# Node stages of a two-layer graph network written out, with row loads ahead, part of an addition moved from TensorE to VectorE, and a scatter without its bounds check

## The chip, the cores and the metric

One core of one Trainium2 chip runs the whole program. The metric is device time in microseconds (us) of one launch, the median of several runs; less is better.

## The reference

100,000 nodes carry 64 scalars and 32 vectors of 3 components (160 floats). 25,000 edges, sorted by `dst`, carry small attributes. Two message-passing layers run one after the other, each ending in a residual sum and a layer norm over the 160 columns:

```python
edge_index = jnp.stack([src, dst])
x = _layernorm(x + _L0_gnn_ref(x, edge_attr_3, edge_attr_64, ..., edge_index))
x = _layernorm(x + _L1_gnn_ref(x, node_vec1, edge_attr_4, edge_attr_8, ..., src, dst))
```

Layer 0, cut to its shape: `w = relu(edge_feature @ W_fc1) @ W_fc2`; `xs, xv = (s @ W_nl0)[dst], (v @ W_nl1)[dst]`; five products of `w`, `xs`, `xv` and the edge direction; `agg = segment_sum(tp, src)`; `out = agg @ W_out + x @ W_skip`; then SiLU on the scalars and a sigmoid gate on the vectors. Layer 1 has the same shape without the gate: messages gathered by `src`, summed by `dst`, and `out = cos(angle) * (x @ W_sc) + sin(angle) * (agg @ W2)`, where `angle` comes from `agg @ W3`.

## The kernel before

The output matmuls of a layer are applied to the messages of each edge, so that the table which is summed has 192 columns (layer 0) or 161 (layer 1). Each layer has an **edge stage** and a **node stage**, so there are four stages in a row.

*Edge stage* (`pe_edges`, `act_edges`, `dve_edges`, `pool_edges`, `sync_edges`). 98 pairs of 128-edge tiles, two pairs to a quad, 49 quads, all written out. GpSimd (POOL) gathers each tile's node rows with an indirect DMA (L454, 128 rows of 644 B), TensorE, ScalarE and VectorE make the messages, TensorE adds up messages of equal node within a quad (L659), ScalarE copies the result into one of 17 slots of `acc` (L783), and POOL adds the quad's 4 tiles to the table `sums` in HBM with 4 indirect DMAs that accumulate (L467). Before the scatters of quad q it waits until all those of quad q-1 have landed. POOL works in the order: next gathers (one pair per quad in layer 0 after 56 pairs ahead, two per quad in layer 1 after 8 ahead), then the scatters of the quad. SyncE (SP) meanwhile loads the edge inputs, and in layer 0 also zeroes both tables (32 DMAs of 2376 KB before the first scatter may start, then 3 DMAs of 483 KB per quad, each three released by the landing of a quad's scatters).

*Node stage* (`sync_nodes`, `pe_nodes`, `act_nodes`, `dve_nodes0`/`dve_nodes1`, `pool_nodes0`/`pool_nodes1`). 196 groups of 512 nodes, each [128 partitions x 4 x columns]. `run_turns` runs a few groups written out, then a hardware loop whose body is 16 groups, then the rest written out. Per group: SP loads the node rows x (322 KB, L397) and the sums (384 or 322 KB, L401), both counted by one semaphore `loaded`; TensorE transposes x (8 transposes, L718, L719) into `xt_psum`; ScalarE copies that to SBUF (L835); TensorE makes the skip products, 8 matmuls of fp32 (L733, L734). In layer 0 it first adds the vector columns of the sums into the same PSUM tile by an identity matmul, two tiles at a time, 128x192 (L731, twice a group). VectorE in layer 0, per group: the gate product (L1020), the statistics of the group before (L997), the scalar part of sums plus product (L1034), mean and variance (L1007), shift (L1045) and variance plus eps (L1054). ScalarE in layer 0, per group: tanh (L825), SiLU (L828), the copy (L835), and the four norm activations (L850). POOL: inverse root (L485) and residual sum (L500). SP then stores the group (L407).

The `o_psum` and `xt_psum` tiles are double buffers, as most small tiles; x and y have rings of 16 and 8. Between the stages TensorE waits for the last scatter and then runs 4 idle products (`pe_warm`, L743), and SP issues no node load before the last scatter has landed.

Of the kernel before, what the change touches and what calls it, by code (L numbers as in the profile page):

```python
# [18 lines left out]
P = 128  # L19
N_NODES, N_EDGES = 100000, 25000  # L20
S, V = 64, 32
V3 = 3 * V
# [9 lines left out]
OUT0 = 96 + V3  # L32
OUT1 = D + 1
EPS = 1e-5
WARM_PRODUCTS = 4


def chunks(words, least, most_words):
# [59 lines left out]

def run_turns(engine, total, unroll, lead, tail, body):

    first = unroll * -(-4 // unroll)
    last = (total - lead) // unroll * unroll
    for s in range(-lead, first):
        body(Turn(0, s, unroll, total))
    with engine.Fori(first // unroll, last // unroll) as i:
        for s in range(unroll):
            body(Turn(i, s, unroll, total))
    for s in range(last, total + tail):
        body(Turn(0, s, unroll, total))


def build_gnn(nc, t_in, out):
# [11 lines left out]
    with ctx:  # L124
# [165 lines left out]
        by_cos = [sb("by_cos%d" % b, [P, BATCH, J]) for b in range(2)]  # L290
        by_sin = [sb("by_sin%d" % b, [P, BATCH, J]) for b in range(2)]

        node_loaded, node_stored = ring("node_loaded", RING), ring("node_stored", RING)

        def served(L, t):

# [3 lines left out]
        def node_layer(k):  # L300
            L = Layer(k)
            L.sums_w = OUT0 if k == 0 else OUT1
            L.x_dram = t_in["x_rows"] if k == 0 else x1_rows
            L.sums = sums0 if k == 0 else sums1
            L.out_w = ROW if k == 0 else D
            L.out_dram = x1_rows if k == 0 else out
            n = lambda x: "%s_n%d" % (x, k)

            L.x = [node_x[:, b, :, :] for b in range(RING)]
            L.agg_slots = RING // 2 if k == 0 else RING  # L310
            L.agg_flat = [node_sums[:, b * J * L.sums_w:(b + 1) * J * L.sums_w] for b in range(L.agg_slots)]
            L.agg = [t.rearrange("p (j w) -> p j w", w=L.sums_w) for t in L.agg_flat]
            L.agg_ring = node_sums[:, 0:L.agg_slots * J * L.sums_w].rearrange("p (b j w) -> p b j w", j=J, w=L.sums_w)
            L.loaded, L.stored = node_loaded, node_stored
# [62 lines left out]
        def zero_after(sp, q):  # L377

            first = ZERO1_PER_QUAD * q
            if first < ZERO_DMAS[1]:  # L380
                sp.wait_ge(layers[0].scattered, 64 * (q + 1))
                for i in range(first, min(first + ZERO1_PER_QUAD, ZERO_DMAS[1])):
                    zero_part(sp, 1, i)

        def sync_nodes(sp, L):
            lead = 8 if L.k == 0 else 14

            def turn(s):
                t = s.plus(lead)
                if t.exists:  # L390
                    b, a = t.slot(RING), t.slot(L.agg_slots)
                    if t.back(RING):
                        if L.k == 0:
                            sp.wait_ge(L.stored[b], 16 * served(L, t.plus(-RING)))
                        else:
                            sp.wait_ge(L.y_ready, t.n - RING + 1)
                    sp.dma_start(L.x[b].rearrange("p j w -> p (j w)"), group(L.x_dram, t, ROW)).then_inc(L.loaded[b], 16)  # L397
                    if L.k == 0 and t.back(L.agg_slots):
                        sp.wait_ge(L.t_ready, t.n - L.agg_slots + 1)
                        sp.wait_ge(L.o_done, t.n - L.agg_slots + 1)  # L400
                    sp.dma_start(L.agg_flat[a], group(L.sums, t, L.sums_w)).then_inc(L.loaded[b], 16)  # L401
                t = s.plus(-3)
                if t.exists:
                    b = t.slot(RING)
                    sp.wait_ge(L.norm_ready, t.n + 1)
                    res = L.x[b] if L.k == 0 else node_y[t.slot(Y_RING)][:, :, :]
                    sp.dma_start(group(L.out_dram, t, L.out_w), res.rearrange("p j w -> p (j w)")).then_inc(L.stored[b], 16)  # L407

            run_turns(sp, GROUPS, RING, lead, 3, turn)
# [7 lines left out]
        def _(sp):  # L417
# [8 lines left out]
            for a in range(2):  # L426
                sp.dma_start(fc1[0][a * S:(a + 1) * S, a, S:2 * S], t_in["fc1_0"]).then_inc(s_setup, 16)
            sync_edges(sp, layers[0])
            sp.wait_ge(layers[0].scattered, 64 * QUADS)
            sync_nodes(sp, nodes[0])  # L430
            sync_edges(sp, layers[1])
            sp.wait_ge(layers[1].scattered, 64 * QUADS)
            sync_nodes(sp, nodes[1])
            wait_stored(sp, nodes[1])
# [4 lines left out]
        def pool_edges(pool, L):  # L439
# [18 lines left out]
            def scatter(q):  # L458
                pool.wait_ge(L.acc_ready, 2 * q + 2)
                pool.wait_ge(L.sidx_ready, q + 1)  # L460
                if q >= 1:
                    pool.wait_ge(L.scattered, 64 * q)
                else:
                    for n, zeroed in enumerate(s_zeroed[L.k]):
                        pool.wait_ge(zeroed, 16 * len(range(n, ZERO_DMAS[L.k], len(s_zeroed[L.k]))))
                for pos, tile in enumerate(ACC_ORDER):
                    gp.indirect_dma_start(  # L467
                        L.sums, bass.IndirectOffsetOnAxis(ap=L.sidx[:, 4 * q + tile:4 * q + tile + 1], axis=0),
                        L.acc[q % ACC_SLOTS][:, pos, :], None, bounds_check=TABLE - 1, oob_is_err=True, compute_op=ALU.add,
                    ).then_inc(L.scattered, 16)  # L470

            done = 0
# [14 lines left out]
        def pool_nodes0(pool, L):  # L487
            gp = nc.gpsimd

            def turn(s):  # L490
# [3 lines left out]
                t = s  # L494
                if t.exists:
                    b, b16 = t.slot(Y_RING), t.slot(RING)
                    wait_apart(pool, L.loaded[b16], 32 * served(L, t))
# [14 lines left out]
        def pool_nodes1(pool, L):  # L512
# [6 lines left out]
            def angles(t, h, stage):  # L519
# [4 lines left out]
                parts = [part[:, n, 0:g, :] for n in range(3)]  # L524
                if stage == 0:
                    for n in range(g):
                        wait_apart(pool, L.loaded[b + n], 32 * served(L, t.plus(n)))
# [174 lines left out]
        def pe_nodes(pe, L):  # L702
# [6 lines left out]
            def turn(s):  # L709
                t = s.plus(2)  # L710
                if t.exists:
                    b, b16 = t.slot(2), t.slot(RING)
                    xt, x = xt_psum[b], L.x[b16]
                    pe.wait_ge(L.loaded[b16], 32 * served(L, t))
# [7 lines left out]
                if t.exists:  # L722
                    b, a = t.slot(2), t.slot(L.agg_slots)
                    o, xT = o_psum[b], node_xT[b]
                    pe.wait_ge(L.xt_ready, t.n + 1)
                    if t.back(2):
                        pe.wait_ge(L.gated_ready if L.k == 0 else L.y_ready, t.n - 1)
                    for h in range(2):
                        two = slice(2 * h, 2 * h + 2)
                        if L.k == 0:  # L730
                            mm(o[:, two, 96:192], ident[:, :], L.agg[a][:, two, 96:192], start=True, stop=False)  # L731
                        for j in (2 * h, 2 * h + 1):
                            mm(o[:, j, 0:so], xT[:, j * P:(j + 1) * P], ws[:, 0:so], start=L.k == 1, stop=L.k == 1)  # L733
                            last = mm(o[:, j, so:so + V3], xT[:, (J + j) * P:(J + j + 1) * P], wv[:, :], start=L.k == 1, stop=L.k == 1 or j % 2 == 1)  # L734
                    last.then_inc(L.o_done, 1)

            run_turns(pe, GROUPS, RING, 4, 3, turn)

        def pe_warm(pe, L):

            pe.wait_ge(L.scattered, 64 * QUADS)
            for _ in range(WARM_PRODUCTS):
                nc.tensor.matmul(bank[0], ident[:, :], earlier[:, :], start=True, stop=True)  # L743

        @block.tensor
        def _(pe):
# [2 lines left out]
            pe.wait_ge(s_zeros, 1)  # L749
            for k in range(2):  # L750
                pe_edges(pe, layers[k])
                pe_warm(pe, layers[k])
                pe_nodes(pe, nodes[k])


# [254 lines left out]
        def dve_nodes0(dve, L):  # L1010
            v = nc.vector

            def turn(s):
# [13 lines left out]
                t = s.plus(1)  # L1027
                if t.exists:
                    b, a = t.slot(2), t.slot(L.agg_slots)
                    dve.wait_ge(L.loaded[t.slot(RING)], 32 * served(L, t))  # L1030
                    dve.wait_ge(L.o_done, t.n + 1)
                    if t.back(2):
                        dve.wait_ge(L.silu_ready, t.n - 1)
                    v.tensor_tensor(node_t[b][:, :, :], o_psum[b][:, :, 0:96], L.agg[a][:, :, 0:96], ALU.add).then_inc(L.t_ready, 1)  # L1034
                t = s.plus(-1)
                if t.exists:
# [153 lines left out]
```

## Time and profile before

| | |
|---|---|
| median of 3 runs | 2827.9 us (2826.0 to 2829.99) |
| the profiled execution: its time / its span | 2809.47 us / 2807.7 us |
| TensorE, VectorE, ScalarE, GpSimd busy | 87%, 74%, 64%, 75% of the span |
| edge stage of layer 0 | 0 to 829 us; scatters from 252 us |
| node stage of layer 0 | 829 to about 1509 us |
| edge stage of layer 1 | about 1511 to 2164 us |
| node stage of layer 1 | 2164 to 2807 us |

No engine is the limit over the whole span: the shares are means over four stages, so the profile is read stage by stage. A row of a timeline is "start us, us, engine line op, tiles, count [idle before it <- what ended the idle time]". In the chain of waits, "issue" is time in which an engine waited for nothing that the profile shows.

### The profile page before, as it was taken

The numbers are of one execution on the slowest core, as the hardware profiler recorded it, in microseconds if no ns is written. First come the engines' busy times: TensorE is split into PE (matmuls) and PEld (weight loads), VectorE is DVE, ScalarE is ACT, GpSimd is POOL, SyncE is SP. The second block draws the span as 40 slices with busy tenths as digits, with TensorE's granted clock in tenths as the row PEclk, the third lists the DMA queues.
The fourth block names the chain that finished last, engine by engine and source line by source line (L and its number), as shares of the span: only waits on it lengthen the run. The fifth ranks groups of instructions, "written<-read, shape, count | busy, mean of one in ns | idle before, by whom it ended". The sixth has DMA issues, their size and how long they took to land.

```text
span 2807.7 us, 65541 instructions
## 1 busy us (share of the span) xinstructions
PE 2437.4 (87%) x18244; PEld 2317.2 (83%) x18244; DVE 2080.1 (74%) x9067; ACT 1785.5 (64%) x4087; POOL 2110.6 (75%) x2139
## 2 busy tenths in 40 slices
PE   5899999876729999999997988988886799999997
PEld 5889999765629999999996878888885788888886
DVE  5777888644408888887886766766663899999998
ACT  3444555322209999998996444444442799999998
POOL 7843777887757777776775888888885788888988
PEclk9999999988769999999998999999998999999999
DMA  9997898878969999999993444444444999999994
GB/s 361 412 413 227 182 228 203 199 151 191 224 128 325 315 315 302 317 316 309 301 313 118 74 74 72 77 72 75 73 70 90 318 318 320 315 315 315 316 318 172
DMA packets 324752, 648.07 MB, mean 231 GB/s; under 512 B 41265, under 2 KB 146737, under 8 KB 316337
## 3 DMA queue, kind: packets, MB, share of 16 engines
q1 hardware_dynamic: 248144, 576.92, 60.4%
q0 software_dynamic: 75264, 67.79, 16.6%
q8 instruction: 81, 1.33, 0.2%
q14 instruction: 143, 1.16, 0.1%
q10 hardware_dynamic: 1120, 0.88, 0.1%
HBM read 338.00 MB, written 307.42 MB: 230 GB/s over the span
## 4 chain that ended last, share of the span: by engine, by line
PE 53%; issue 17%; POOL 11%; DMA 7%; DVE 6%; ACT 4%; POOLq 1%; SPq 0%; DVEq 0%; ACTq 0%
PE wide L659 8%; PE wide L636 6%; PE wide L734 6%; PE wide L733 5%; PE wide L731 4%; PE wide L683 4%; DMA hid<-in_hidden_in 3%; PE wide L680 3%; ACT arena L850 3%; PE wide L669 3%; POOL sums L467 3%; POOL arena L454 3%; DMA sums<-arena,sidx 3%; PE wide L646 3%; PE wide L718 3%
## 5 line engine op out<-in xcount | busy, mean ns | idle before, releaser
L467 POOL DMA_INDIRECT sums<-arena,sidx x392 | 638.5, 1629 | 272.4 <-issue 186.0
L850 ACT ACTIVATE arena<-arena,node_shift,node_rstd 128x160 f32<-128x160 f32 x1568 | 684.7, 510 | 13.7 <-POOL node_shift L593 10.7
L733 PE MATMUL wide<-w_skip_s,same 128*128 128x96 f32 (+1 forms) x3136 | 584.3, 268 | 59.8 <-DVE arena L1080 59.5
L734 PE MATMUL wide<-w_skip_v,same 128*128 128x96 f32 x3136 | 629.1, 282 | 0.0
L733 PEld LDWEIGHTS wide<-w_skip_s,same 128*128 128x128 f32 x3136 | 495.8, 192 | 99.7 <-issue 99.2
L485 POOL TENSOR_TENSOR node_rstd<-node_varp,minus_half 128x4 f32<-128x4 f32 x392 | 398.5, 1017 | 203.9 <-DVE node_varp L1054 154.1
L734 PEld LDWEIGHTS wide<-w_skip_v,same 128*128 128x128 f32 x3136 | 478.0, 193 | 0.0
L835 ACT ACTIVATE same<-wide 128x1024 f32<-128x1024 f32 x392 | 393.5, 1004 | 83.3 <-PE wide L719 83.3
L767 ACT ACTIVATE wx<-wide 128x896 f32<-128x896 f32 (+1 forms) x196 | 164.4, 839 | 398.0 <-PE wide L637 394.3
L997 DVE BATCH_NORM_STATS2 node_stats<-arena 128x6 f32<-128x160 f32 x1568 | 390.4, 311 | 0.1
L718 PE MATMUL wide<-ident,arena 128*128 128x128 f32 x1568 | 364.3, 273 | 1.2 <-DMA arena<-sums 1.2
L719 PE MATMUL wide<-ident,arena 128*128 128x128 f32 x1568 | 364.2, 273 | 0.0
L659 PE MATMUL wide<-msg,same 128*128 128x192 f32 (+1 forms) x1960 | 326.7, 313 | 3.1 <-DVE msg L981 2.0
L500 POOL TENSOR_TENSOR arena<-arena 128x640 f32<-128x640 f32 x196 | 281.5, 1436 | 46.6 <-DVE arena L1020 31.1
L669 PE MATMUL wide<-hid,w_fc 128*128 128x128 f32 x784 | 133.6, 296 | 206.0 <-issue 146.6
L669 PEld LDWEIGHTS wide<-hid,w_fc 128*128 128x128 f32 x784 | 113.1, 201 | 224.8 <-issue 205.8
L659 PEld LDWEIGHTS wide<-msg,same 128*128 128x128 f32 x1960 | 294.2, 190 | 4.2 <-DVE msg L981 2.6
L1069 DVE SCALAR_TENSOR_TENSOR wide<-wide,by_cos,arena 128x160 f32<-128x160 f32 x784 | 242.6, 376 | 54.7 <-POOL by_cos L564 53.8
L636 PE MATMUL wide<-w_fc_in_s,hsT 128*128 128x288 f32 (+1 forms) x784 | 265.1, 421 | 4.5 <-ACT xvT L795 4.5
L454 POOL DMA_INDIRECT arena<-in_x_rows,dst_cols x196 | 208.0, 1061 | 58.0 <-issue 57.6
L587 POOL TENSOR_TENSOR arena<-arena,by_sin 128x640 f32<-128x640 f32 x196 | 245.9, 1255 | 5.2
L454 POOL DMA_INDIRECT arena<-x_rows,src_cols x196 | 197.1, 1005 | 65.3 <-issue 55.2
(112 smaller groups left out, 5297.9 us busy)
## 6 DMA issues: line engine op xcount, KB each, us to landing
sums<-zeros SPq DMA_DIRECT2D x32, 2376.0 KB, 22.0
arena<-sums SPq DMA_DIRECT2D x196, 384.0 KB, 5.1
sums<-zeros SPq DMA_DIRECT2D x132, 483.0 KB
arena<-in_x_rows SPq DMA_DIRECT2D x196, 322.0 KB, 4.2
x_rows<-arena SPq DMA_DIRECT2D x196, 322.0 KB, 3.9
arena<-x_rows SPq DMA_DIRECT2D x196, 322.0 KB, 3.6
arena<-sums SPq DMA_DIRECT2D x196, 322.0 KB, 4.7
out_rows<-arena SPq DMA_DIRECT2D x196, 320.0 KB, 3.3
```

Of the source, the lines that this page charges most:

```text
L454: gp.indirect_dma_start(L.got[b][:, a, :], None, L.rows, bass.IndirectOffsetOnAxis(ap=L.gather_key[:, 2 * n + a:2 * n + a + 1], axis=0)).t ...
L467: gp.indirect_dma_start(L.sums, bass.IndirectOffsetOnAxis(ap=L.sidx[:, 4 * q + tile:4 * q + tile + 1], axis=0), L.acc[q % ACC_SLOTS][:, po ...
L485: nc.gpsimd.tensor_tensor(node_rstd[b][:, :], node_varp[b][:, :], minus_half[:, 0:J], ALU.pow).then_inc(L.rstd_ready, 1)
L636: mm(pWX[:, a, 0:end], edge_hsT[t % 2][:, a * TILE:(a + 1) * TILE], fc2_in_s[:, :], start=True, stop=True)
L659: last = mm(C[:, pos, :], same[:, at:at + TILE], msg[:, a, :], start=a == tile, stop=a == 3)
L718: nc.tensor.transpose(xt[:, j * P:(j + 1) * P], x[:, j, 0:P], ident[:, :])
L719: last = nc.tensor.transpose(xt[:, (J + j) * P:(J + j + 1) * P], x[:, j, D - P:D], ident[:, :])
L733: mm(o[:, j, 0:so], xT[:, j * P:(j + 1) * P], ws[:, 0:so], start=L.k == 1, stop=L.k == 1)
L734: last = mm(o[:, j, so:so + V3], xT[:, (J + j) * P:(J + j + 1) * P], wv[:, :], start=L.k == 1, stop=L.k == 1 or j % 2 == 1)
L835: f(node_xT[b][:, :], xt_psum[b][:, 0:XT], ACT.Copy).then_inc(L.xt_ready, 1)
L850: last = f(res[:, j, :], y[:, j, :], ACT.Identity, bias=node_shift[b][:, j:j + 1], scale=node_rstd[b][:, j:j + 1])
L997: last = nc.vector.bn_stats(node_stats[:, j, :], node_y[t.slot(Y_RING)][:, j, :])
```

## The change

1. `run_turns` has no loop any more: all 196 groups of both node stages are written out on every engine.
2. The semaphore `loaded` becomes `x_loaded` and `sums_loaded`. The first 8 (layer 0) or 14 (layer 1) groups' x rows are loaded by `load_x_ahead`, which runs before the wait for the last scatter, once the edge stage has read its gathered rows.
3. `pe_warm` is replaced by `pe_free`, which waits for the edge stage's readers and writers of PSUM and not for the last scatter.
4. In layer 0 the identity matmul (L731) stays for tiles 0 and 1 of a group; for tiles 2 and 3 VectorE adds the sums in place in PSUM.
5. The scatter loses `bounds_check=TABLE - 1, oob_is_err=True`.

ScalarE's four norm activations per group stay as they are.

```diff
 def run_turns(engine, total, unroll, lead, tail, body):
-    first = unroll * -(-4 // unroll)
-    last = (total - lead) // unroll * unroll
-    for s in range(-lead, first):
-        body(Turn(0, s, unroll, total))
-    with engine.Fori(first // unroll, last // unroll) as i:
-        for s in range(unroll):
-            body(Turn(i, s, unroll, total))
-    for s in range(last, total + tail):
+    for s in range(-lead, total + tail):
         body(Turn(0, s, unroll, total))
...
+        def load_x(sp, L, t):
+            b = t.slot(RING)
+            sp.dma_start(L.x[b].rearrange("p j w -> p (j w)"), group(L.x_dram, t, ROW)).then_inc(L.x_loaded[b], 16)
+
+        def load_x_ahead(sp, L):
+            for n in range(AHEAD[L.k]):
+                load_x(sp, L, Turn(0, n, RING, GROUPS))
...
-                    sp.dma_start(L.x[b].rearrange("p j w -> p (j w)"), group(L.x_dram, t, ROW)).then_inc(L.loaded[b], 16)
+                    if t.back(lead):
+                        load_x(sp, L, t)
...
-                    sp.dma_start(L.agg_flat[a], group(L.sums, t, L.sums_w)).then_inc(L.loaded[b], 16)
+                    sp.dma_start(L.agg_flat[a], group(L.sums, t, L.sums_w)).then_inc(L.sums_loaded[b], 16)
...
             sync_edges(sp, layers[0])
+            sp.wait_ge(layers[0].features_up, PAIRS)
+            load_x_ahead(sp, nodes[0])
             sp.wait_ge(layers[0].scattered, 64 * QUADS)
             sync_nodes(sp, nodes[0])
             sync_edges(sp, layers[1])
+            sp.wait_ge(layers[1].features_up, PAIRS)
+            sp.wait_ge(layers[1].geo_ready, PAIRS)
+            wait_stored(sp, nodes[0])
+            load_x_ahead(sp, nodes[1])
             sp.wait_ge(layers[1].scattered, 64 * QUADS)
...
-                        L.acc[q % ACC_SLOTS][:, pos, :], None, bounds_check=TABLE - 1, oob_is_err=True, compute_op=ALU.add,
+                        L.acc[q % ACC_SLOTS][:, pos, :], None, compute_op=ALU.add,
...
                     for h in range(2):
                         two = slice(2 * h, 2 * h + 2)
-                        if L.k == 0:
+                        summed = L.k == 0 and h == 0
+                        if summed:
                             mm(o[:, two, 96:192], ident[:, :], L.agg[a][:, two, 96:192], start=True, stop=False)
...
+                    two = o_psum[b][:, 2:4, 96:192]
+                    v.tensor_tensor(two, two, L.agg[a][:, 2:4, 96:192], ALU.add)
                     v.tensor_tensor(node_t[b][:, :, :], o_psum[b][:, :, 0:96], L.agg[a][:, :, 0:96], ALU.add).then_inc(L.t_ready, 1)
```

## Rows read from the trace of the kernel before

**Rows 1.** Windows view: busy time of each engine, TensorE clock, DMA share, rate.

```profile
core 0: us, PE busy (x) PEld busy (x) DVE busy (x) ACT busy (x) POOL busy (x), PEclk, DMA share, GB/s
252.00:524.00 272.00, 272.00 (x1921) 262.60 (x1920) 219.96 (x796) 139.01 (x306) 209.02 (x134) 1.00 0.83 191
...
757.00:830.00 73.00, 19.16 (x105) 17.63 (x106) 8.88 (x32) 5.52 (x12) 45.12 (x29) 0.64 0.57 102
...
840.00:1490.00 650.00, 635.25 (x5386) 633.17 (x5385) 527.57 (x2861) 600.32 (x1335) 464.26 (x382) 1.00 0.91 309
...
1515.00:2125.00 610.00, 538.00 (x3603) 502.84 (x3604) 421.24 (x1719) 258.30 (x572) 484.25 (x373) 0.96 0.45 73
...
2190.00:2790.00 600.00, 552.06 (x4609) 512.76 (x4608) 590.83 (x2495) 568.34 (x1383) 536.20 (x909) 1.00 0.89 303
```

**Rows 2.** Timeline of POOL, layer 0's edges: first scatters of two quads.

```profile
650.18 1.63 POOL L467 DMA_INDIRECT sums<-arena,sidx  x1 [0.30 <-issue]
...
660.37 1.63 POOL L467 DMA_INDIRECT sums<-arena,sidx  x1 [0.30 <-issue]
```

**Rows 3.** Timeline of POOL, layer 1's edges: first scatters of two quads.

```profile
1595.60 1.62 POOL L467 DMA_INDIRECT sums<-arena,sidx  x1 [0.30 <-issue]
...
1608.45 1.62 POOL L467 DMA_INDIRECT sums<-arena,sidx  x1 [0.30 <-issue]
```

**Rows 4.** Source view of L467 and L454: duration ns min/median/max, first and last start.

```profile
L467 POOL DMA_INDIRECT sums<-arena,sidx x392: 1548/1582/2608, 252.4 to 2161.1; - x196
...
L454 POOL DMA_INDIRECT arena<-x_rows,src_cols x196: 942/1000/1241, 1511.2 to 2124.3; - x196
```

**Rows 5.** Chain of waits: a quad's last scatter from issue to landing.

```profile
692.43 8.36 DMA sums<-arena,sidx
...
2131.22 3.39 DMA sums<-arena,sidx
```

**Rows 6.** Timeline of PE, layer 1's first pairs: the first product of two pairs.

```profile
1544.59 0.70 PE L636 MATMUL wide<-w_fc_in_s,hsT 128*128 128x256 f32 x2
...
1549.96 0.70 PE L636 MATMUL wide<-w_fc_in_s,hsT 128*128 128x256 f32 x2
```

**Rows 7.** Chain of waits in layer 0's node stage: groups, and a turn of the loop.

```profile
1119.53 0.33 PE wide L731 x2
...
1120.72 0.35 PE wide L731 x2
...
1122.81 0.33 PE wide L731 x2
...
1162.76 3.23 issue
```

**Rows 8.** Timeline of ACT, the same stage, just after a turn of the loop.

```profile
1113.99 0.31 ACT L825 ACTIVATE node_gate<-msg 128x128 f32<-128x128 f32 x1 [2.90 <-DVE msg L1034]
...
1117.06 0.30 ACT L825 ACTIVATE node_gate<-msg 128x128 f32<-128x128 f32 x1
```

**Rows 9.** Timeline of DVE, the same stage and place.

```profile
1114.69 0.55 DVE L1020 SCALAR_TENSOR_TENSOR arena<-node_gate,wide 128x384 f32<-128x384 f32 x1
...
1117.48 0.55 DVE L1020 SCALAR_TENSOR_TENSOR arena<-node_gate,wide 128x384 f32<-128x384 f32 x1
```

**Rows 10.** Groups of instructions, 252 to 524 us: busy us, mean ns.

```profile
L976 DVE TENSOR_TENSOR outer<-wide,unit 128x192 f32<-128x192 f32 x44 | 15.7, 358 | 47.2 <-PE wide L683 45.2 <-issue 2.0
```

**Rows 11.** Timeline of PE, start of layer 0's node stage.

```profile
829.22 5.14 PE L743 MATMUL wide<-earlier,ident 128*128 128x512 f32 x8 [47.61 <-DMA sums<-arena,sidx]
...
837.36 0.49 PE L731 MATMUL wide<-arena,ident 128*128 128x192 f32 x2
```

**Rows 12.** Timeline of SP, start of layer 1's node stage.

```profile
2164.52 0.35 SPq L397 DMA_DIRECT2D arena<-x_rows  x1
```

**Rows 13.** Chain of waits, the same start: eighth group's sums from issue to landing.

```profile
2172.37 9.14 DMA arena<-sums
```

**Rows 14.** DMA view, 252 to 524 us: instruction queue, packets, MB, share.

```profile
q8 instruction: 16, 0.26, 0.4%
```

More of the change, by code:

```diff
@@ L34 @@
 EPS = 1e-5
-WARM_PRODUCTS = 4
 def chunks(words, least, most_words):
@@ L291, in build_gnn @@
         by_sin = [sb("by_sin%d" % b, [P, BATCH, J]) for b in range(2)]
-        node_loaded, node_stored = ring("node_loaded", RING), ring("node_stored", RING)
+        x_loaded, sums_loaded, node_stored = ring("x_loaded", RING), ring("sums_loaded", RING), ring("node_stored", RING)
+        AHEAD = (8, 14)
         def served(L, t):
@@ L313, in node_layer @@
             L.agg_ring = node_sums[:, 0:L.agg_slots * J * L.sums_w].rearrange("p (b j w) -> p b j w", j=J, w=L.sums_w)
-            L.loaded, L.stored = node_loaded, node_stored
+            L.x_loaded, L.sums_loaded, L.stored = x_loaded, sums_loaded, node_stored
             L.xt_done, L.xt_ready, L.o_done = sem(n("xt_done")), sem(n("xt_ready")), sem(n("o_done"))
@@ L383, in zero_after @@
                     zero_part(sp, 1, i)
+        def load_x(sp, L, t):
[4 more added lines that the diff above has]
+                load_x(sp, L, Turn(0, n, RING, GROUPS))
         def sync_nodes(sp, L):
-            lead = 8 if L.k == 0 else 14
+            lead = AHEAD[L.k]
             def turn(s):
@@ L496, in turn @@
                     b, b16 = t.slot(Y_RING), t.slot(RING)
-                    wait_apart(pool, L.loaded[b16], 32 * served(L, t))
+                    wait_apart(pool, L.x_loaded[b16], 16 * served(L, t))
                     pool.wait_ge(L.silu_ready, t.n + 1)
@@ L526, in angles @@
                     for n in range(g):
-                        wait_apart(pool, L.loaded[b + n], 32 * served(L, t.plus(n)))
+                        wait_apart(pool, L.x_loaded[b + n], 16 * served(L, t.plus(n)))
+                        wait_apart(pool, L.sums_loaded[b + n], 16 * served(L, t.plus(n)))
                     gp.tensor_tensor(raw, L.agg_ring[:, b:b + g, :, 0], node_x[:, b:b + g, :, D], ALU.mult).then_inc(L.angle_step, 1)
@@ L713, in turn @@
                     xt, x = xt_psum[b], L.x[b16]
-                    pe.wait_ge(L.loaded[b16], 32 * served(L, t))
+                    pe.wait_ge(L.x_loaded[b16], 16 * served(L, t))
                     if t.back(2):
@@ L725, in turn @@
                     pe.wait_ge(L.xt_ready, t.n + 1)
+                    if L.k == 0:
+                        wait_apart(pe, L.sums_loaded[t.slot(RING)], 16 * served(L, t))
                     if t.back(2):
@@ L729, in turn, with pe_free @@
                         two = slice(2 * h, 2 * h + 2)
-                        if L.k == 0:
+                        summed = L.k == 0 and h == 0
+                        if summed:
                             mm(o[:, two, 96:192], ident[:, :], L.agg[a][:, two, 96:192], start=True, stop=False)
                         for j in (2 * h, 2 * h + 1):
-                            mm(o[:, j, 0:so], xT[:, j * P:(j + 1) * P], ws[:, 0:so], start=L.k == 1, stop=L.k == 1)
-                            last = mm(o[:, j, so:so + V3], xT[:, (J + j) * P:(J + j + 1) * P], wv[:, :], start=L.k == 1, stop=L.k == 1 or j % 2 == 1)
+                            mm(o[:, j, 0:so], xT[:, j * P:(j + 1) * P], ws[:, 0:so], start=not summed, stop=not summed)
+                            last = mm(o[:, j, so:so + V3], xT[:, (J + j) * P:(J + j + 1) * P], wv[:, :], start=not summed, stop=not summed or j % 2 == 1)
                     last.then_inc(L.o_done, 1)
             run_turns(pe, GROUPS, RING, 4, 3, turn)
[L739 to L743, printed above, removed]
+        def pe_free(pe, L):
+            pe.wait_ge(L.pt_ready, PAIRS)
+            pe.wait_ge(L.x_ready, PAIRS)
+            pe.wait_ge(L.lhs_ready, PAIRS)
+            pe.wait_ge(L.acc_ready, 2 * QUADS)
+            pe.wait_ge(L.msg_ready, PAIRS)
         @block.tensor
@@ L751, in _ @@
                 pe_edges(pe, layers[k])
-                pe_warm(pe, layers[k])
+                pe_free(pe, layers[k])
                 pe_nodes(pe, nodes[k])
@@ L1029, in turn @@
                     b, a = t.slot(2), t.slot(L.agg_slots)
-                    dve.wait_ge(L.loaded[t.slot(RING)], 32 * served(L, t))
+                    dve.wait_ge(L.sums_loaded[t.slot(RING)], 16 * served(L, t))
                     dve.wait_ge(L.o_done, t.n + 1)
```

## The prediction

> **What bounds the kernel now.** I read the windows view first, one window per stage, because the page's shares are means over four stages with different limits [rows 1]; then the timelines of the engine that each stage points to, then the chain of waits for what stands between.
>
> *Edges, layer 0.* From 252 to 524 us TensorE is busy for all 272 us, but the stage does not end with TensorE: from 757 to 830 us it does 19 us of work in 73 us [rows 1]. What ends the stage is POOL. The first scatters of neighbouring quads stand 10.2 us apart where POOL never waits, with gaps of only 0.30 us of issue [rows 2], and a quad that waits for the landing of the one before takes longer: from its last scatter's issue to landing it is 8.36 us beside the zeroing DMAs and 3.39 us where the queues are quiet [rows 5]. From the first scatter at 252.4 us [rows 4] to the last landing at 829.2 us (the warm products of TensorE start on it [rows 11]) the 49 quads take 577 us, 11.8 us each.
>
> *Edges, layer 1.* Quads stand 12.85 us apart on POOL, again with 0.30 us gaps [rows 3]: four scatters of 1.58 us and four gathers of 1.00 us [rows 4], each with 0.30 us of issue, are 12.7 us. TensorE alone would be faster: before POOL became late its pairs stood 5.37 us apart [rows 6], which is 10.74 us a quad.
>
> *Nodes, layer 0.* TensorE is busy 635 of 650 us for 192 groups, 3.385 us a group [rows 1]. Inside the loop a group is 3.28 us [rows 7], back to back. A turn of the loop shows 3.23 us of issue [rows 7], of which the buffers win back about half: 16 x (3.385 - 3.28) = 1.7 us a turn is lost. The others are close behind. ScalarE without a wait needs 3.07 us a group [rows 8], VectorE 2.79 us [rows 9], and the DMA engines are at a share of 0.91 [rows 1], so 0.91 x 3.385 = 3.08 us a group if they could be filled wholly.
>
> *Nodes, layer 1.* VectorE is busy 590.83 of 600 us [rows 1], so 3.125 us a group of which 3.08 us are work.
>
> **The change, part by part.** The sums are made against the profiled execution (2809.5 us, span 2807.7 us, so 1.8 us around it), which is 18.4 us, or 0.65%, below the median of the runs; the same difference is then taken from the median.
>
> *The scatter without bounds.* 392 scatters, 1.582 us each against 1.000 us for a gather of the same number of rows, which has no bounds check [rows 4]. The scatter differs in two things, the check and the accumulating write, and no row separates them. So one scatter gets cheaper by 0 (all of the excess is the accumulation; nothing in the code is added, so not below) to 0.58 us (all of it is the check). I take the middle, 0.29 us: each of the two nearest rows, the scatter itself and the gather, differs from the new scatter in one feature. In layer 0 POOL's own row is the limit of a quad, or POOL's row up to the fourth issue plus a landing, and both get shorter by the four scatters: 49 x 4 x 0.29 = 57 us. Gathers keep TensorE waiting there, and 10.6 us a pair and quad is still above its 6.2 us (44 pairs in 272 us [rows 10]), so nothing else takes over. In layer 1 POOL is the limit from about 1583 to 2125 us, 42 quads of 12.85 us [rows 3], then 4 quads of scatters alone: 46 x 1.16 = 53 us. The new quad, 11.7 us, still lies above TensorE's 10.74 us.
>
> *x rows ahead.* They are issued when the last gathered rows have been read, beside the last scatters. 14 loads of 322 KB in layer 1, 8 in layer 0. Queued behind them on SP are only the sums' loads. The price is one quad's landing at 8.36 instead of 3.39 us [rows 5], 5 us in each layer, between 0 and twice that. This is what the Trainium skill (DMA: Bandwidth & Descriptors, "Issuing engines are not separate DMA queues") would have one expect: transfers run on the same 16 DMA engines and interleave, whichever engine started them, so a load ahead is not free because another queue issued it. By that rule and these rows the 5 us stay in; if queues were separate the sum would be 10 us lower.
> What it gives: in layer 1 the eighth group's sums, which POOL's first batch needs, land 17.0 us after SP's first load of the stage [rows 12, 13], behind 15 other loads. With half the bytes it is half, 8 us gained, less 1 us for a cold start of TensorE: 7 us. In layer 0 the first sums product comes 8.1 us after the last landing [rows 11]; half of that is saved, less 2 us because the warm products are gone and the granted clock before them was 0.64 [rows 1]: 2 us. The other waits of the new semaphores name the same DMAs as before and cost nothing; POOL's batch has 8 more waits, all long satisfied but the first.
>
> *The identity matmul.* TensorE loses one L731 a group. It occupies 0.35 us of the chain [rows 7], and behind it a weight load that it covered shows again for some 0.03 us: 3.28 - 0.32 = 2.96 us. VectorE gets one addition of 128x192 from PSUM; the nearest row is 0.358 us, a product of the same size that reads PSUM [rows 10], of which some 0.09 us overlap the next instruction (in its timeline starts stand that much closer than durations): 2.79 + 0.27 = 3.06, at most 3.15 us. Queued behind the new instruction are L1034, and with it ScalarE's tanh and the gate product, on which TensorE's reuse of `o_psum` waits; with two buffers that loop has two groups' time (over 6 us) for about 4 us of work.
>
> *Loops written out.* All engines lose the turns. With the matmul gone, what is late next in layer 0 is four things close together: ScalarE 3.07, DMA 3.08, VectorE 3.06, TensorE 2.96 us. Four engines that close, each waiting for another in order, do not run at the highest of the four; I take 3.12 us, between 3.07 (ScalarE never waits) and 3.28 us (TensorE's old group, loop gone): 192 x (3.385 - 3.12) = 51 us, 20 to 60. In layer 1: 192 x (3.125 - 3.08) = 9 us, 0 to 9.
>
> **Sum:** (57 - 5) + (53 - 5) + 51 + 9 + 7 + 2 = 169 us. Profiled execution 2640 us, median 2827.9 - 169 = 2659 us.
>
> **The rivals.**
>
> *The check costs nothing.* The scatter stays at 1.58 us, since all its excess is the accumulation. For it: the accumulating DMA has to read its row too. Against: the check is one comparison for each of 128 rows, which could be 0.58 us. Then -10 + 69 = 59 us: 2769 us.
>
> *The check is all of the excess.* Scatters at 1.00 us. Layer 0 gains 49 x 4 x 0.58 - 5 = 109 us; in layer 1 TensorE takes over at 10.74 us, 46 x 2.11 = 97 us, and its tail is no longer POOL's, so the loads ahead cost nothing. With 69 us of the nodes: 275 us, 2553 us. For it: scatter durations do not differ between rows of 768 and 644 B (the minimum, 1.548 us, is near the median [rows 4]), so it is not the bytes.
>
> *A wait takes the matmul's place.* The chain o_psum, L1034, tanh, gate is now longer by the addition, and DMA has little room; node groups of layer 0 stay at 3.28 us. Against: two buffers, as above. 192 x 0.16 = 31 us less gain: 2690 us.
>
> *Slower: fetching the written-out stages.* Node instructions no longer come from a loop's body. From 252 to 524 us, written out already, TensorE runs 3841 matmuls and weight loads while 16 packets of an instruction queue move [rows 1, 14], some 240 records for each; the node stages have 19988 such records [rows 1], so 83 packets. If each stopped TensorE as a turn of the loop does, 3.23 us [rows 7], that were 268 us: 2659 + 268 = 2927 us. It decides from 169 / 83 = 2.0 us a packet. Against: in that window TensorE is busy 272.00 of 272 us with the DMA share at 0.83, so its packets cost nothing; the node stages have 0.91.
> The Trainium skill (Runtime: NRT & Kernel Launch, "Instruction fetch mechanics") says that a straight program is streamed ahead by the sequencer and that a taken branch breaks this. The turn's 3.23 us agree with the second half; by the first half this rival gets nothing. No stage here streams beside a DMA share above 0.9 with loads in both directions, so I leave it a small chance.
>
> **How the numbers follow.** Middle case 0.37; no gain from the bounds 0.27; whole gain 0.26; layer 0's nodes stay 0.07; slower 0.03. The likeliest gives 2659 us, and its own range is 2625 to 2700 us (0.2 to 0.37 us a scatter, 3.07 to 3.2 us a group). The range for 8 in 10 must take in both ends of the bounds: 2545 to 2775 us. About 0.2%, 6 us, is what a measurement of this kernel can tell from no change; all cases but the last lie far beyond: faster 0.96, same 0.01, slower 0.03.
>
> **What the changed profile would show.** The scatter's mean duration, 1.29 us by the middle case, 1.0 or 1.58 by the rivals, and the distance of quads in layer 1, 11.7 us against 10.74 or 12.85. TensorE's group in layer 0's nodes at 2.96 us of work in 3.12, with ScalarE busy for over 0.97 of the time; no pause every 16 groups. VectorE's new row at 0.35 us x196. Layer 1's nodes with VectorE's share up from 0.985 by a point. Instruction queues with more packets and no pauses at regular distance. Wrong would be: a landing of several quads at 8 us and more beside the loads ahead, regular stops of TensorE in the node stages, or a node group of layer 0 above 3.28 us.

## The result and the profile after

| | before | changed |
|---|---|---|
| median of 4 runs | 2828.94 us (2826.0 to 2838.19) | 2758.47 us (2753.77 to 2760.82) |
| profiled execution, its time / span | 2809.47 / 2807.7 us | 2758.22 / 2755.4 us |

The ratio is 0.9746, with a 95% interval of 0.9721 to 0.9771: 70 us less. The forecast was 2659 us with a range of 2545 to 2775 us. The time lies inside the range, 17 us from its slow end, but the gain is 70 us where 169 us were forecast: the forecast was wrong. The profiled execution of the kernel before was 19.5 us faster than the median, so the two spans differ by only 52 us. By stage, between four marks that every trace has (the start of POOL's last scatter of layer 0, of its first gather of layer 1, of its last scatter of layer 1, and the end):

| us | edges 0 | nodes 0 | edges 1 | nodes 1 | span |
|---|---|---|---|---|---|
| before | 825.7 | 685.5 | 649.9 | 646.6 | 2807.7 |
| changed | 842.4 | 620.8 | 652.0 | 640.2 | 2755.4 |
| difference | +16.7 | -64.7 | +2.1 | -6.4 | -52.3 |

The expected gain of both edge stages, 100 us, is not there. Windows view of the changed kernel, one window in each of the last three stages, with the columns of [rows 1]:

```profile
core 0: us, PE busy (x) PEld busy (x) DVE busy (x) ACT busy (x) POOL busy (x), PEclk, DMA share, GB/s
855.00:1450.00 595.00, 593.72 (x5055) 580.35 (x5053) 583.53 (x3091) 591.00 (x1351) 468.94 (x388) 1.00 0.96 337
1470.00:2080.00 610.00, 540.16 (x3633) 504.93 (x3632) 423.91 (x1730) 260.43 (x577) 484.69 (x374) 0.97 0.47 72
2140.00:2740.00 600.00, 551.24 (x4607) 511.77 (x4605) 591.01 (x2495) 572.17 (x1387) 536.96 (x912) 1.00 0.90 302
```

Nodes 0 is a stage in which ScalarE (ACT) is now busy for 591 of 595 us; before it was 600 of 650 [rows 1]. The two windows below it are those of [rows 1] again, nearly to the digit. The source view of the changed kernel's scatter and its timeline say why edges 1 did not move:

```profile
L477 POOL DMA_INDIRECT sums<-arena,sidx x392: 1548/1582/2846, 253.5 to 2115.3; - x196
```

```profile
1598.69 1.62 POOL L477 DMA_INDIRECT sums<-arena,sidx  x1 [0.30 <-issue]
...
1611.57 1.62 POOL L477 DMA_INDIRECT sums<-arena,sidx  x1 [0.30 <-issue]
```

The scatter's least and median durations are 1548 and 1582 ns, as in [rows 4], and quads stand 12.88 us apart, as in [rows 3].

The chain of waits of the changed kernel in layer 0's nodes (start us, us, what), which answers to [rows 7]:

```profile
1099.67 0.44 ACT node_gate L841
1100.11 0.06 issue
1100.17 1.18 ACT same L851
1101.35 1.07 ACT arena L866 x3
1102.42 0.30 issue
1102.72 0.45 ACT node_gate L841
```

It is all ScalarE. A group takes 1102.72 - 1099.67 = 3.05 us, close to the 3.07 us that ScalarE needed without a wait in [rows 8]. From 860 to 1450 us ScalarE's instructions and their issue make up 98.6% of the chain; TensorE is off it.

The rows loaded ahead show their price and their gain. Timeline of POOL at the end of edges 0 and edges 1, first scatters of quads, and its first row of layer 1's nodes; then SP's x loads ahead and first sums loads; then TensorE's first product on the sums:

```profile
793.11 1.55 POOL L477 DMA_INDIRECT sums<-arena,sidx  x1 [2.74 <-ACT arena L799]
...
807.21 1.55 POOL L477 DMA_INDIRECT sums<-arena,sidx  x1 [6.99 <-DMA sums<-arena,sidx]
...
817.13 1.55 POOL L477 DMA_INDIRECT sums<-arena,sidx  x1 [2.80 <-DMA sums<-arena,sidx]
...
2085.51 1.55 POOL L477 DMA_INDIRECT sums<-arena,sidx  x1 [2.64 <-DMA sums<-arena,sidx]
...
2099.90 1.55 POOL L477 DMA_INDIRECT sums<-arena,sidx  x1 [7.16 <-DMA sums<-arena,sidx]
...
2109.68 1.55 POOL L477 DMA_INDIRECT sums<-arena,sidx  x1 [2.66 <-DMA sums<-arena,sidx]
...
2128.17 0.28 POOL L539 TENSOR_TENSOR angle_raw<-arena 128x32 f32<-128x32 f32 x1 [11.36 <-DMA arena<-sums]
```

```profile
794.50 5.85 SPq L381 DMA_DIRECT2D arena<-in_x_rows  x8
...
845.90 4.40 SPq L405 DMA_DIRECT2D arena<-sums  x8
...
2089.61 3.21 SPq L381 DMA_DIRECT2D arena<-x_rows  x6
...
2118.68 6.82 SPq L405 DMA_DIRECT2D arena<-sums  x14
```

```profile
848.96 0.98 PE L745 MATMUL wide<-arena,ident 128*128 128x192 f32 x2 [43.34 <-DMA arena<-sums]
```

The quad beside which the x rows are loaded takes 14.1 us in layer 0 and 14.4 us in layer 1, where the next one takes 9.9 and 9.8: 4.2 and 4.6 us paid. In layer 0 SP issues its first sums load at 845.90 us, when the last scatter has landed, so the first product comes 3.1 us after the landing instead of 8.1 [rows 11]; in layer 1 POOL's batch starts 9.5 us after SP's first sums load (2118.68 us) instead of 17.0 [rows 12, 13].

### The profile page after: what moved, and what is told of

It reads as the page before. It is cut to its first block, busy times and chain, and to the rows that moved or that the text cites. A ratio compares the mean times of both kernels' runs of the same rounds, so it can differ in the third digit from the quotient of the medians.

```text
span 2755.4 us, 59576 instructions
## 1 busy us (share of the span) xinstructions
PE 2382.1 (86%) x17836; PEld 2257.1 (82%) x17836; DVE 2129.9 (77%) x9263; ACT 1770.4 (64%) x4087; POOL 2113.3 (77%) x2139
## 3 DMA queue, kind: packets, MB, share of 16 engines
q0 software_dynamic: 75264, 67.79, 17.3%
## 4 chain that ended last, share of the span: by engine, by line
PE 37%; ACT 18%; issue 16%; POOL 10%; DVE 9%; DMA 9%; SPq 1%; DVEq 0%; POOLq 0%; ACTq 0%
ACT arena L866 10%; PE wide L670 9%; PE wide L647 6%; ACT same L851 5%; DMA hid<-in_hidden_in 4%; PE wide L694 4%; DVE wide L1087 4%; PE wide L691 4%; PE wide L680 4%; POOL node_rstd L495 3%; DVE node_stats L1013 3%; PE wide L657 3%; ACT node_gate L841 3%; PE wide L648 3%; DMA sums<-zeros 2%
## 5 line engine op out<-in xcount | busy, mean ns | idle before, releaser
L866 ACT ACTIVATE arena<-arena,node_shift,node_rstd 128x160 f32<-128x160 f32 x1568 | 724.5, 612 | 11.3 <-POOL node_shift L604 8.8
L747 PE MATMUL wide<-w_skip_s,same 128*128 128x96 f32 (+1 forms) x3136 | 591.7, 270 | 80.9 <-DVE arena L1098 80.6
L747 PEld LDWEIGHTS wide<-w_skip_s,same 128*128 128x128 f32 x3136 | 488.1, 193 | 120.8 <-issue 120.3
L851 ACT ACTIVATE same<-wide 128x1024 f32<-128x1024 f32 x392 | 433.1, 1105 | 16.6 <-PE wide L730 16.6
```

Source lines behind the costliest of these rows:

```text
L851: f(node_xT[b][:, :], xt_psum[b][:, 0:XT], ACT.Copy).then_inc(L.xt_ready, 1)
L866: last = f(res[:, j, :], y[:, j, :], ACT.Identity, bias=node_shift[b][:, j:j + 1], scale=node_rstd[b][:, j:j + 1])
```

## The experiments

They ran on three chips: e1 to e4 on one, e5 and e7 to e9 on a second, e10 and e11 on a third. There the kernel before took 2832.5, 2819.0 and 2840.2 us in the median, so each ratio is to the kernel before on the same chip. Stages are read from one trace of each kernel. Layer 0's nodes, with the code of before, take 685.5 us (before), 691.6 (e1), 684.8 (e7) and 693.8 us (e11): a difference of a few us between two such traces proves little by itself.

**The bounds check alone.** The kernel before with

```diff
-                        L.acc[q % ACC_SLOTS][:, pos, :], None, bounds_check=TABLE - 1, oob_is_err=True, compute_op=ALU.add,
+                        L.acc[q % ACC_SLOTS][:, pos, :], None, compute_op=ALU.add,
```

> The kernel before with one edit: the scatter loses its bounds check. Theory A (the check costs POOL nothing, all of the scatter's excess over a gather is something else): the scatter's median stays at 1.58 us, quads of layer 1 stay 12.85 us apart, and the time stays within 6 us of before. Rival (the check is not seen in POOL's duration but its loss slows the stage, since the profile of the changed kernel has its last scatter of layer 0 land 16.7 us later than before, at 845.9 instead of 829.2 us): 10 to 20 us slower than before in the median, with the last landing of layer 0 near 846 us.

Measured: ratio to before 0.998 (0.9962 to 0.9998). Source view of its scatter:

```profile
L467 POOL DMA_INDIRECT sums<-arena,sidx x392: 1548/1582/2752, 253.2 to 2175.0; - x196
```

The check costs POOL nothing that shows. The rival is out as well: the stage of layer 0 ended 11 us later than in the profile of before, but the median is not longer. That stage varies with the same work in it. In the seven traces in which layer 0's edge stage has no loads ahead (before, this one, e2, e3, e7, e8 and e11) its last scatter starts at 825.7, 836.7, 837.8, 838.8, 832.3, 831.5 and 848.6 us, 835.9 us in the mean. The profile of before is the shortest of them, so the +16.7 us of the table are for the larger part this: against the mean they are 6.5 us, of which the loads ahead cost 4.2. Traces of one chip lie close together (836.7, 837.8 and 838.8 us; 832.3 and 831.5 us), but runs of the kernel before on one chip spread over 18 us, so whether it is the chip or the run stays open.

**The scatter without its accumulation.** The changed kernel with

```diff
-                        L.acc[q % ACC_SLOTS][:, pos, :], None, compute_op=ALU.add,
+                        L.acc[q % ACC_SLOTS][:, pos, :], None,
```

> The changed kernel with the scatters as plain writes: the accumulation is left out, so that rows hit by several quads keep one quad's sum only. Theory A (the whole excess of a scatter over a gather, 0.58 us, is the accumulation): the scatter's median falls from 1.58 to about 1.0 us. Then the working of the rival for a whole gain is tested too: quads of layer 1 go from 12.85 to TensorE's 10.74 us, layer 1's edge stage is some 97 us shorter, layer 0's up to 109 us. Rival (it is the direction, a write to scattered rows, and not the accumulation): the median stays at 1.58 us and the stages stay as long.

This kernel leaves out sums that the result needs; it is there for its time alone. Measured: ratio to before 0.9056 (0.9025 to 0.9087), 2553.74 beside 2818.96 us. Source view of its scatter, then its TensorE timeline in layer 1's edges, the first product of each pair:

```profile
L477 POOL DMA_INDIRECT sums<-arena,sidx x392: 965/1031/1802, 251.9 to 1910.6; - x196
```

```profile
1701.09 0.70 PE L647 MATMUL wide<-w_fc_in_s,hsT 128*128 128x256 f32 x2
...
1706.47 0.70 PE L647 MATMUL wide<-w_fc_in_s,hsT 128*128 128x256 f32 x2
...
1711.84 0.48 PE L647 MATMUL wide<-w_fc_in_s,hsT 128*128 128x256 f32 x1
```

Nearly the whole excess of a scatter over a gather is the accumulation: it falls from 1582 to 1031 ns, where a gather takes 1000. The DMA view shows another difference, in the queue of POOL's transfers (packets, MB, share), of the changed kernel and of this one:

```profile
q0 software_dynamic: 75264, 67.79, 17.3%
...
q0 software_dynamic: 37632, 67.79, 8.8%
```

The same bytes move in twice the packets when they are accumulated. That the packets are what costs POOL its time is not shown. What I worked out for a scatter as cheap as a gather holds: a quad of layer 1 takes 10.75 us (1701.09 to 1711.84), and from 1500 to 1850 us the chain of waits is TensorE's alone. Edges 1 is 548.4 us, 104 us shorter than in the changed kernel (97 expected), edges 0 743.3 us, 99 us shorter (up to 109 expected).

**The node stages written out, alone.** The loop of `run_turns` replaced as in the change, in the kernel before.

> The kernel before with the node stages written out and nothing else. Theory A (TensorE bounds layer 0's nodes at 3.28 us a group as soon as the loop's turns are gone): layer 0's node stage is 192 x 0.105 = 20 us shorter, layer 1's 6 us as in the changed kernel, together 26 us or 0.9% faster. Rival (the turn of the loop is what holds the group at 3.385 us also through the other engines, and ScalarE's 3.07 us is reached without the matmul's edit): 60 us faster in layer 0 alone, some 66 in all.

Measured: ratio 0.9888 (0.9863 to 0.9912). Nodes 0 is 666.5 us, 19.0 us shorter than in the trace of before and 25.1 us shorter than in that of e1, on the same chip (20 expected, 60 by the rival); nodes 1 is 648.0 us, no shorter than before. Windows view in nodes 0:

```profile
860.00:1480.00 620.00, 620.00 (x5290) 620.00 (x5289) 519.83 (x2831) 596.62 (x1319) 457.95 (x378) 1.00 0.95 319
```

TensorE is busy for 620 of 620 us, with its weight loads too, and a group takes the 3.28 us that it took inside the loop. Fetching straight code beside a DMA share of 0.95 stopped it nowhere, though the two instruction queues moved 324 packets instead of 224 over the whole run: the slower rival is out. The Trainium skill (Runtime: NRT & Kernel Launch, "Instruction fetch mechanics") has a straight program streamed ahead, and this row agrees.

**Half the vector sums on VectorE, alone.** The kernel before, with its loop, and

```diff
-                        if L.k == 0:
+                        summed = L.k == 0 and h == 0
+                        if summed:
                             mm(o[:, two, 96:192], ident[:, :], L.agg[a][:, two, 96:192], start=True, stop=False)
...
+                    v.tensor_tensor(two, two, L.agg[a][:, 2:4, 96:192], ALU.add)
```

> The kernel before, with its loop, and only the identity matmul of tiles 2 and 3 moved to VectorE as an addition in place. Theory A (ScalarE becomes the bound, 3.07 us a group, and since it has no slack a turn of the loop costs the whole 3.2 us of issue): 3.07 + 3.2/16 = 3.27 us a group, 22 us faster than before. Rival (a turn still costs 1.7 us net): 3.17 us a group, 41 us faster. If the gains of this edit and of the written-out loop add up, the sum with 20 us from the loop must reach the 65 us that the changed kernel gains in this stage; if they only count together, each alone gives 20 us.

Measured: 1.1% **slower**, ratio 1.0113 (1.0082 to 1.0143), where 22 us faster were expected. Nodes 0 did about what theory A said: 663.2 us, 22.3 us shorter than in the trace of before. Against the trace of before the two gains alone are 19.0 + 22.3 = 41 us, and together, without the loads ahead (e8 below), 60.7 us. That fits a turn of the loop that costs its whole issue once ScalarE has no slack, but against e1 on the same chip the two are 25.1 + 28.4 = 54 us, so how much they give only together stays open. What made the kernel slower is layer 1's node stage, 708.9 instead of 646.6 us, whose code the edit does not touch. Its waits (who waits for whom, us in total, times, longest):

```profile
DVE wide L1072 <- issue: 47.0, 10, 6.0
```

VectorE stops ten times, once a turn of the loop, for 4.7 us, and waits for nothing that the profile shows. In the kernel before it did not stop for issue there at all. The DMA view has one more difference, in a queue that fetches instructions (packets, MB, share), before and here:

```profile
q14 instruction: 143, 1.16, 0.1%
...
q14 instruction: 192, 1.57, 0.2%
```

That is 49 packets more, some five for each of the ten stops.

**Is it where the loop's body lies?** First 24 empty instructions on VectorE ahead of layer 1.

> The kernel before with 24 empty instructions on VectorE between layer 0's nodes and layer 1's edges, about as many as the addition of e3_vector_half put into VectorE's code ahead of there. e3_vector_half lost 62 us in layer 1's node stage, whose own code it does not touch. Theory A (where the loop's body lies in VectorE's instruction stream sets what a turn costs): layer 1's node stage grows from 642 to about 700 us and VectorE stops 4 to 6 us at each of its turns; the kernel is 50 to 62 us slower. Rival (the loss in e3_vector_half came from the data or from TensorE's clock, or from its own new instruction): no change beyond 6 us, since 24 empty instructions take under 2 us.

Measured: ratio 0.9996 (0.9973 to 1.0018), nodes 1 647.8 us. The trace has 9067 instructions of VectorE, as many as before, and none of the 24, and queue q14 moved 142 packets. I take it that they did not reach the program; either way this run tells nothing on the theory. Second, 36 writes that are in the trace, as many as e3's additions ahead of that loop:

```diff
             dve_nodes0(dve, nodes[0])
+            for i in range(36):
+                v.memset(pad[:, i:i + 1], 0.0)
             dve_edges(dve, layers[1])
```

> The kernel before with 36 writes of one column to an unused tile on VectorE, between layer 0's nodes and layer 1's edges; this puts the body of its loop in layer 1's nodes 36 instructions later, where e3_vector_half had it. The empty instructions of e7_nops are not in the compiled program, so that kernel ran as the one before. Theory A (the place of the body in VectorE's stream sets what a turn costs): layer 1's node stage grows by some 60 us, with stops of 4 to 6 us of VectorE at its own turns, and the kernel is 50 to 65 us slower. Rival (something else in e3_vector_half, such as TensorE's shorter code): no change beyond 6 us.

Measured: ratio 1.0227 (1.0188 to 1.0265), from two runs; nodes 1 713.9 us, 67.3 us longer than before. Its wait in that stage:

```profile
DVE wide L1070 <- issue: 46.4, 10, 5.3
```

The same ten stops, and queue q14 again moved 192 packets. The new tile `pad` also moves other tiles in SBUF, but e3 has no such tile and the same stops. So the place of a loop's body in VectorE's stream decides whether its turns cost nothing or 6 to 7 us each, and the stops come with more fetching of instructions; the written-out stages are free of that.

**Loads ahead, alone.** The kernel before with `load_x_ahead`, the two semaphores and `pe_free`, its loop, matmuls and bounds kept.

> The kernel before, with its loop, matmuls and bounds check, and only the x rows loaded ahead, the two semaphores and no warm products. Theory A: each layer pays 4 to 5 us in the landing of one quad's scatters beside the loads, and gets back 5 us in layer 0 (first product 3 instead of 8 us after the last landing) and 8 us in layer 1: 4 us faster, within 6 us of no change. Rival (loads beside the scatters slow several quads): 5 to 15 us slower, with three or more quads of 14 us at the end of an edge stage.

Measured: ratio 0.9981 (0.9965 to 0.9996), 1 to 10 us faster, as theory A has it. One quad of layer 0 takes 14.2 us (796.77 to 811.00 us), the last ones after it 9.9 to 10.0. Nodes 1 is 640.6 us, where the traces of the same chip without loads ahead and without e3's stops have 648.6 (e1) and 648.0 us (e2).

**The change without them.** `load_x_ahead` taken out, x loaded in `sync_nodes` from the first group.

> The changed kernel without the loads ahead: all x rows are loaded after the last scatter, as before; loops, matmul, bounds and semaphores as changed. Theory A (each layer pays 4 to 5 us and gets 5 to 8 us): 2 to 6 us slower than the changed kernel, so a ratio of 0.975 to 0.977 to the kernel before. Rival (the loads ahead are worth nothing or harm): 0.970 to 0.974.

Measured: ratio to before 0.976 (0.9737 to 0.9783). The changed kernel's is 0.9746 (0.9721 to 0.9771): the intervals overlap, so the times don't tell which is faster. The stages show both halves, in traces of different chips: edges 1 646.4 us, 5.6 us shorter than in the changed kernel, nodes 1 647.4 us, 7.2 us longer, nodes 0 624.8 us, 4.0 us longer.

**POOL's other work early.** The changed kernel with

```diff
-            L.gathers_ahead = 56 if k == 0 else 8
+            L.gathers_ahead = 56 if k == 0 else 12
...
+                if L.k == 0 and q == 0:
+                    for n in range(done, PAIRS, NORM_PAIRS):
+                        norms(n)
                 scatter(q)
```

> The changed kernel with two moves on POOL: the last 6 of the 14 powers for the edge norms run before the first scatter of layer 0, in the 74 us in which POOL waits for the zeroed table, and layer 1 gathers 12 pairs ahead instead of 8 before its first scatter, in 12 us of waiting. Theory A (POOL's row sets both edge stages): layer 0 some 3 us shorter for each of 6 powers, 10 to 18 us, and layer 1 6 us shorter, since two quads become 9.9 instead of 12.85 us; ratio to before 0.966 to 0.969. Rival (the landings of the scatters set layer 0's quads, and the powers hide behind them): layer 0 stays, 6 us gained, ratio 0.972 to 0.973.

Measured: ratio 0.9702 (0.9676 to 0.9729). POOL's timeline, powers before the first scatter:

```profile
177.98 15.47 POOL L454 TENSOR_TENSOR vec_r<-vec_n,minus_half 128x14 f32<-128x14 f32 x6
252.85 1.68 POOL L480 DMA_INDIRECT sums<-arena,sidx  x1 [59.40 <-issue]
```

Edges 1 is 646.0 us, 6.0 us shorter, as said. Edges 0 is 828.5 us against 842.4 of the changed kernel, 14 us, in the expected 10 to 18, but these are traces of different chips. Against e8, on the same chip, edges 0 is 2.9 us shorter, and e8 does not pay the 4.2 us of the loads ahead, so the powers gave some 7 us. The ratio of 0.9702 too lies between the 0.966 to 0.969 of theory A and the 0.972 to 0.973 of the rival: what the early powers are worth is less than I expected or not yet measured.

**ScalarE relieved.** The kernel of e9 with

```diff
-                    for j in range(J):
+                    for j in range(3 if L.k == 0 else J):
                         last = f(res[:, j, :], y[:, j, :], ACT.Identity,
...
+                    gp.tensor_scalar(L.x[t.slot(RING)][:, 3, 0:D], node_y[t.slot(Y_RING)][:, 3, :], node_rstd[b][:, 3:4], node_shift[b][:, 3:4],
+                                     ALU.mult, ALU.add).then_inc(L.norm3_ready, 1)
```

> The kernel of e9_pool_early with the fourth tile's norm of layer 0 (y to x, 128x160) moved from ScalarE to POOL, with a semaphore of its own. Theory A (after the change ScalarE alone holds layer 0's nodes at 3.056 us a group, the others are just behind): ScalarE falls to some 2.65 us, VectorE's 583.5 us for 195 groups, 2.99 us, become the bound, and the stage is 10 to 14 us shorter; ratio to before 0.965 to 0.967. Rival (the DMA engines, at a share of 0.96 with 337 GB/s, or VectorE slowed by POOL's extra work hold the stage): nothing gained or up to 20 us lost, ratio 0.970 to 0.977.

Measured: ratio to before 0.966 (0.9632 to 0.9688), the lowest of the kernels that keep the accumulation, though its interval overlaps that of e9. Nodes 0 is 608.5 us, 11.9 us shorter than in e9 (10 to 14 expected). Windows view, then VectorE's timeline, then TensorE's and VectorE's near the start of the stage, three groups apart:

```profile
850.00:1430.00 580.00, 580.00 (x5033) 578.48 (x5033) 574.07 (x3058) 528.49 (x1147) 551.28 (x571) 1.00 0.98 347
```

```profile
1100.53 0.54 DVE L1054 SCALAR_TENSOR_TENSOR arena<-node_gate,wide 128x384 f32<-128x384 f32 x1
...
1103.52 0.54 DVE L1054 SCALAR_TENSOR_TENSOR arena<-node_gate,wide 128x384 f32<-128x384 f32 x1
```

```profile
871.75 0.49 PE L763 MATMUL wide<-arena,ident 128*128 128x192 f32 x2
...
880.62 0.49 PE L763 MATMUL wide<-arena,ident 128*128 128x192 f32 x2
```

```profile
871.22 0.34 DVE L1069 TENSOR_TENSOR wide<-wide,arena 128x192 f32<-128x192 f32 x1
...
880.23 0.34 DVE L1069 TENSOR_TENSOR wide<-wide,arena 128x192 f32<-128x192 f32 x1
```

VectorE now has a group every 2.99 us, without a wait after the first groups, and ScalarE fell to 528 of 580 us. TensorE is busy for 580 of 580 us, and the chain of waits from 860 to 1430 us names it nearly throughout. But at the start of the stage its groups stand 8.87 / 3 = 2.96 us apart while VectorE's stand 9.01 / 3 = 3.00 apart; TensorE runs ahead, and from 990 us on both keep 2.99 at a fixed distance. So VectorE bounds the stage, with TensorE 0.03 us behind it. That ScalarE alone held the changed kernel at 3.05 us is shown: 196 groups that are 0.06 us shorter make 12 us, and the stage is 11.9 us shorter.

## Why the prediction was wrong, point by point

**The step that failed is the scatter.** I gave the loss of the bounds check 0.29 us a scatter, the middle between nothing and the whole excess over a gather, and so 52 + 48 = 100 us in the edge stages. It measured 0.00 us (e1), and 0.55 of the 0.58 us of excess are the accumulation (e5). The mistake was to take the middle between two causes, check and accumulation, when no row showed that they share the cost. If one of them is all of it, the result is 2769 or 2553 us, and the forecast stood where neither is. The rival "the check costs nothing", which had a chance of 0.27, names the mechanism and gave 2769 us, 11 us from the result. That it is so close is in part luck: as far as these traces tell, its sum had some 9 us too little for layer 0's nodes and 9 us too much for the turns of the loop in layer 1.

**What bounds the edge stages was right.** POOL's row, then TensorE at 10.74 us a quad once POOL is cheaper: e5 shows 10.75 us.

**Nodes 0 gained more than forecast**, 64.7 us against 51 + 2. I took 3.12 us a group, since four engines so close would not all keep to the highest of them. They do: 3.05 us, ScalarE's own time, with DMA at a share of 0.96. VectorE's addition cost less than estimated: 583.5 us for 195 groups, 2.99 us, instead of 3.06. TensorE's own group is the 2.96 us of the forecast, seen at the start of the stage, before it is held back (timeline of the changed kernel):

```profile
872.89 0.49 PE L745 MATMUL wide<-arena,ident 128*128 128x192 f32 x2
...
875.84 0.49 PE L745 MATMUL wide<-arena,ident 128*128 128x192 f32 x2
```

Later in the stage they stand 3.06 us apart.

**Nodes 1 gained less**: I gave the turns of the loop 9 us there and they were worth nothing (e2: 648.0 us against 646.6). VectorE's idle 9 us of [rows 1] are something else, which the changed kernel still has. Waits in nodes 1, before and changed:

```profile
DVE wide L1069 <- POOL by_cos L564: 8.2, 23, 0.6
...
DVE wide L1087 <- POOL by_cos L575: 8.0, 23, 0.5
```

Once every eight groups VectorE waits for POOL's factors, 8 us in all. I took all idle time for turns without looking at what ended it.

**The loads ahead** were priced nearly right: 4.2 and 4.6 us paid for 5 each, 7.5 us won in layer 1 for 8. (Without that price the gain would have been 10 us higher; where the forecast says 10 us lower, it can only mean the time.) In layer 0 the first product came 5.0 us earlier, where 4 less 2 were forecast. After 43 us without work TensorE's first products ran at the lower clock, 1.2 GHz: the granted clock is 0.50 from 848 to 855 us, and two of L745 take 0.98 us against 0.49 in [rows 11]. That cost about 1 us, as far as traces of different chips can tell: the stage is 4.0 us shorter than in e8.

**The slower rival** got 0.03 and did not come; e2 shows why.

## What to carry to other kernels

Where a cost has two possible causes, forecast one of them and put the other in the range; the middle is a result that comes only if both share the cost. Before an edit is made for an engine's sake, look for a row that isolates what it removes: here one kernel with the edit alone, or one without the accumulation, settled it. Engines that alternate over double buffers can run at the pace of the slowest of them, even with three others within 4%, so the next bound can be read off a stretch in which that engine never waits. TensorE's busy share does not show it: in the changed kernel it is 593.72 of 595 us in a stage that ScalarE bounds; the distance of its groups before anything holds them does.

## What was not expected of the hardware

- An accumulating scatter of 128 rows holds POOL for 1582 ns, the same scatter as a plain write for 1031 ns, and a bounds check adds nothing to it. The accumulated rows move in more packets, 75264 against 37632 on that queue, for equal bytes.
- A loop's turn on VectorE costs nothing or about 6 us, by 36 instructions' difference in where its body lies: 646.6 against 713.9 us for one stage (e11), 708.9 us in e3. With the stops an instruction queue moves 192 packets instead of 143. What in its place decides was not tried.
- Layer 0's edge stage varies by 23 us between traces of kernels whose code there is equal but for the bounds check (825.7 to 848.6 us). Its quads wait for scatters that land beside the zeroing DMAs; whether that or the chip is the cause was not tried.
